# A two-layer graph network: four picked tiles per iteration in place of five, six in place of seven

### What is the reference?

```python
def layer0(x, row, col, edge_attr):              # edge_attr: 16 features
    h = concatenate([x[row], edge_attr], axis=1)
    h = maximum(h @ w1a + b1a, 0.0) @ w1b + b1b  # 96 hidden features
    agg = segment_sum(h, col) / maximum(count(col), 1.0)
    h2 = maximum(concatenate([x, agg], axis=1) @ w2a + b2a, 0.0)
    return h2 @ w2b + b2b
def layer1(x, row, col, edge_attr):              # edge_attr: 32 features
    m = relu(x[row] + edge_attr)
    return (1.0 + eps) * x + segment_sum(m, col)
h = maximum(layernorm(x), 0.0);  x = x + layer0(h, src, dst, edge_attr_16)
h = maximum(layernorm(x), 0.0);  x = x + layer1(h, src, dst, edge_attr_32)
```

### Which lines change?

The list of picks loses its entry for slot 3, tile 3, so that the second layer has six picks in an iteration. The first layer also leaves out slot 3, tile 4, and has four. The tiles that are no longer picked are gathered. Banks and row buffers of the picks are assigned anew, the preparation codes six rows for an iteration in place of seven, and the 32 contraction rows of an edge tile without a pick are set to zero once.

```diff
 PICK_TABLE = (Pick(0, 4, 1, 0), Pick(1, 4, 2, 1), Pick(1, 3, 0, 5), Pick(2, 4, 3, 2), Pick(3, 4, 4, 3),
-              Pick(3, 3, 5, 6), Pick(4, 4, 6, 4))
+              Pick(4, 4, 5, 4))
+UNPICKED_SLOT = 3
 PICK_ROWS = len(PICK_TABLE)
-LAYER_PICKS = ((tuple(pick for pick in PICK_TABLE if pick.tile == TILES - 1),) * 2,
+LAYER_PICKS = ((tuple(pick for pick in PICK_TABLE if pick.tile == TILES - 1 and pick.slot != UNPICKED_SLOT),) * 2,
                (PICK_TABLE, PICK_TABLE))
...
                         nc.vector.tensor_copy(by_place[:, :, SLOTS:PICK_ROWS],
-                                              sources_by_iter[:, :, 1:4:2, TILES - 2]).then_inc(division, 1)
+                                              sources_by_iter[:, :, 1:2, TILES - 2]).then_inc(division, 1)
...
                     nc.vector.memset(edges[64:PICK_ROW, :, 0:P], 1.0)
+                    nc.vector.memset(edges[PICK_ROW:P, :, 0:P], 0.0)
...
-                wide_home = [0, 1, 2, 0, 1] * 2
+                wide_home = [n % 3 for n in range(ROUND)]
             else:
                 LOOK, SELECT = 2, 1
-                pick_home = [0, 1, 2, 5, 6, 0, 1, 2, 5, 6, 0, 1, 2, 5]
+                pick_home = [0, 1, 2, 5, 0, 1, 2, 5, 0, 1, 2, 6]
...
-                        pe.wait_ge(picks_copied, picks_before(turn) + (picks_of(k, turn)[0] + ROUND + 1))
+                        for n in picks_of(k, turn):
+                            pe.wait_ge(picks_copied, picks_before(turn) + (n + ROUND + 1))
...
-                            nc.scalar.activation(message[k][:, TILES - 1, 0:row],
-                                                 bank[edge_home[k]][:, (TILES - 1) * H1:TILES * H1], ACT.Relu)
+                            if tiles < TILES:
+                                nc.scalar.activation(message[k][:, TILES - 1, 0:row],
+                                                     bank[edge_home[k]][:, (TILES - 1) * H1:TILES * H1], ACT.Relu)
```

### Where does the old version spend its time?

The page is one execution under the profiler, slowest core; times in us unless marked ns, Lnnn a source line. Parts: engine busy times, 40 slices in busy tenths (PEclk is TensorE's granted clock), DMA queues, the critical chain, the costliest instruction groups (busy, mean ns, idle before and its releaser), DMA issues. The chain is left out here.

```text
span 6149.2 us, 107195 instructions
## 1 busy us (share of the span) xinstructions
PE 5888.7 (96%) x32834; PEld 5057.4 (82%) x32835; DVE 3765.8 (61%) x9176; ACT 4365.4 (71%) x8711; POOL 4599.4 (75%) x4859
## 2 busy tenths in 40 slices
PE   7999999999999999999988999999999999999998
PEld 6887777777777777777777888888888888888887
DVE  6544444444444444444447777777777777777777
ACT  6766666666666666666656777777777777777776
POOL 6777777777777777777766777777777777777777
PEclk9999999999999999999998999999999999999999
DMA  4222222222222222222221222222222222222221
GB/s 123 66 65 66 68 66 66 65 65 65 66 67 66 66 65 65 65 67 67 66 49 45 53 53 53 47 53 53 53 49 50 53 53 52 47 53 53 53 49 45
DMA packets 331462, 367.43 MB, mean 60 GB/s; under 512 B 87161, under 2 KB 256536, under 8 KB 331166
## 3 DMA queue, kind: packets, MB, share of 16 engines
q0 software_dynamic: 152000, 160.05, 13.7%
q1 hardware_dynamic: 46276, 130.67, 6.5%
q10 hardware_dynamic: 133146, 76.25, 4.4%
HBM read 358.17 MB, written 8.46 MB: 60 GB/s over the span
## 5 line engine op out<-in xcount | busy, mean ns | idle before, releaser
L1036 PE MATMUL bank<-part_high,owner_hot 125*128 125x448 f32 (+1 forms) x10500 | 4002.7, 381 | 148.2 <-ACT owner_hot L1147 147.5
L1036 PE MATMUL bank<-part_low,owner_hot 125*128 125x448 f32 (+1 forms) x10500 | 3895.5, 371 | 0.0
L1007 POOL DMA_INDIRECT gathered<-projected_rows,indices x2500 | 2365.1, 946 | 768.6 <-issue 700.4
L1007 POOL DMA_INDIRECT gathered<-hidden_rows,indices x2250 | 2149.9, 956 | 696.7 <-issue 610.1
L1036 PEld LDWEIGHTS bank<-part_high,owner_hot 125*128 125x128 f32 x10500 | 1978.6, 188 | 362.3 <-ACT owner_hot L1147 162.1
L1036 PEld LDWEIGHTS bank<-part_low,owner_hot 125*128 125x128 f32 x10500 | 1977.4, 188 | 198.3 <-issue 0.2
L1142 ACT ACTIVATE owner_hot<-owner_in,minus_piece 125x256 fp32r<-125x256 f32 (+2 forms) x3948 | 1591.7, 484 | 36.6 <-PE bank L1036 10.0
L1147 ACT ACTIVATE owner_hot<-owner_hot 125x1792 fp32r<-125x1792 f32 (+1 forms) x750 | 1275.9, 1701 | 23.8
L1311 DVE TENSOR_TENSOR gathered<-gathered,bank 128x384 f32<-128x384 f32 x625 | 346.3, 554 | 1347.3 <-DMA gathered<-projected_rows,indices 1238.0
L1276 DVE SCALAR_TENSOR_TENSOR hidden<-window_f,places_now,bank 128x512 f32<-128x512 f32 x1500 | 1102.6, 735 | 100.8 <-PE bank L1036 100.6
L1165 ACT ACTIVATE messages<-bank 128x96 f32<-128x96 f32 x625 | 157.5, 252 | 938.7 <-DVE gathered L1311 932.2
(11 more groups left out here) (129 smaller groups left out, 2511.1 us busy)
## 6 DMA issues: line engine op xcount, KB each, us to landing
owner_in<-owner_rows SPq DMA_DIRECT2D x188, 448.0 KB
edges<-in_edge ACTq DMA_DIRECT2D x124, 400.0 KB
gathered<-projected_rows,indices POOLq DMA_INDIRECT x2500, 2.5
gathered<-hidden_rows,indices POOLq DMA_INDIRECT x2250, 2.4
hidden<-owner_rows SPq DMA_DIRECT2D x62, 448.0 KB, 3.5
edges<-in_edge ACTq DMA_DIRECT2D x124, 200.0 KB
projected_rows<-projected SPq DMA_DIRECT2D x25, 168.0 KB
sources<-in_src_cols SPq DMA_DIRECT2D x1, 1562.5 KB, 7.2
```

The lines of the kernel that those rows point to most:

```text
L1007: pool.indirect_dma_start(gathered_rows(k, row)[:, t, :], None, table, bass.IndirectOffsetOnAxis(ap=index(k, odd(turn))[:, t:t + 1], axis= ...
L1036: last = nc.tensor.matmul(bank[pick_home[home]][:, 0:PITCH * D].rearrange("p (f b) -> p f b", b=PITCH)[:, :, 0:rows.shape[2]], pick_hot(pi ...
```

### How long did it take before?

| | before |
|---|---|
| median of three runs | 6150.16 us |
| the profiled execution | 6151.47 us, span 6149.2 us |
| granted TensorE clock, mean | 0.993 |
| TensorE busy | 5888.7 us (96%) |
| GpSimd busy | 4599.4 us (75%) |
| ScalarE busy | 4365.4 us (71%) |
| VectorE busy | 3765.8 us (61%) |
| indirect DMAs issued, first and second layer | 2500 and 2250 |
| one-hot matmuls (line 1036) | 21,000 |

### Did it help?

Slower: a run takes 5.2% more time than it did.

The kernel after the change takes 6467.06 us (median of 8 runs, 6463.87 to 6471.46). The kernel before, timed again beside it, took 6150.43 us (8 runs). The ratio is 1.0515, with a 95% interval of 1.0503 to 1.0526: 317 us slower. The profiled execution took 6467.24 us, with a span of 6465.5 us.

The account below looks back on a forecast made before the run. The prediction took GpSimd's issuing of gathers, one every 1.25 us, to bound both layers: 6150 + 312 for 250 more gathers - 17 taken back gave about 6445 us, range 6425 to 6470.

Parts of the forecast that it names:

- GpSimd had no slack though it was shown as 75% busy: Both layers: the 0.30 us before each gather belongs to issuing, so gathers fill 5980 of the span's 6149 us.
- TensorE, 96% busy, would give next to nothing back: Both layers: 14 matmuls fewer per iteration only give TensorE slack; the 0.30 us gap is no wait they would shorten.
- The opposite reading: Both layers: TensorE paces GpSimd through pick counts, its 148 us one-hot waits vanish too; near 5950 us, faster at 0.05.
- 250 gathers at 1.25 us, +312 us: Both layers: one gather more in each of 125 iterations, at GpSimd's step of 1.25 us, adds 312 us.
- The 17 us taken back: Credit against the added gathers: 15 us of real waiting for picks in both layers, 2 us for shorter preparation.
- 19 and 21 us: First and second layer: gather time beyond the bare step of 1.246 and 1.256 us, the most that could come back.

### Why was the prediction right?

The prediction was 6445 us, with a range of 6425 to 6470, and slower at 0.93. The kernel came out at 6467.06 us, 317 us slower than before, inside the range, 3 us below its upper end.

**The main cause.** GpSimd issues the indirect DMAs of both layers back to back, one every 1.25 us, and that sets the time of both layers. The change adds one gather to each of the 125 iterations of each layer, 250 in all. Adding 250 gathers into an unused buffer, with every pick of the kernel before kept, cost 320.6 us (one run of 6458.85 against 6138.29 us on the same chip). Keeping the change's fewer picks and leaving out the gathers in their place, so that the rows of one tile of each iteration are missing, gave 6140.18 us, no different from the kernel before (ratio 1.0002, 0.9993 to 1.0012).

**GpSimd had no slack though it was shown as 75% busy: right.** The prediction read the 0.30 us of idle time ahead of every gather as part of issuing. The gathers with these gaps filled 5980 of 6149 us. After the change they fill 3289.8 + 3007.3 = 6297.1 of 6465.5 us, and the ordinary gap stays at 0.30 us. The Trainium skill, page "Perfetto Trace Analysis", section "What 'DMA-bound' means", has a kernel bound by the sequencer that issues its DMAs when that track is solid DMA slices. The trace agrees in kind, with a difference: here each slice of 0.95 us is followed by 0.30 us shown as idle, so the track isn't solid and is the limit all the same.

**TensorE, 96% busy, would give next to nothing back: right.** Leaving out half of the products of every pick took TensorE's busy time from about 5890 to 4419.7 us, and the kernel took 6131.09 us, 7 us less than the kernel before beside it. The opposite reading, with the gap as TensorE pacing GpSimd through the counts of picks and a time near 5950 us, is refuted by that run.

**250 gathers at 1.25 us, +312 us: right to 1.5%.** The two stretches of gathers grew by 156.5 and 160.7 us. In the second layer 8.6 us come from the gathers' own busy time beyond 125 more at the old mean (2278.0 - 2149.9 - 125 x 0.956 = 8.6 us); the mean rose from 956 to 959 ns. The two traces show which gathers these are. Those that ran beside both of VectorE's steps on a slot's messages took 1.02 us on the mean, all others 0.947, and their number rose from 283 to 396 (the last section has the rows). Whether VectorE slows them, and why more of them fall together with it after the change, no run tried.

**The 17 us taken back: the step that failed.** The prediction held 19 and 21 us to be more than the bare step of gathers, part of it real waiting for picks, and credited 15 us for it and 2 us for the shorter preparation. Real waiting was there, but little of it: one gap of 7.91 us and two of 0.98 and 0.91 us early in the second layer, 9.8 us in all, of which none was left when half of the products of every pick were left out. After the change 3.9 us of such gaps were left, so about 6 of the 15 us came back, and the 8.6 us of longer gathers in the same layer took more than that away. About half of the 19 and 21 us, by an estimate from the timeline, was the rounding of an ordinary gap of 0.304 us on the mean to 0.30, which grows with the number of gathers; the 469 gaps that the profile puts down to TensorE were of this kind, since the longest was 0.3 us. The preparation before the first gather shortened by 0.5 us. Without this term the sum would have been 6462 us, 5 us from the measurement. That the time still fell inside the range, by 3 us, owes something to luck: the range reached 8 us above that sum.

**The granted clock fell and cost nothing.** The mean went from 0.993 to 0.927. It is no part of the loss: with the fewer picks and without the additional gathers it was 0.936, at the time of before.

What stays open is what the 1.25 us consist of. The rows gathered are 96 floats wide in the first layer and 32 in the second, and the step in the kernel before is 3133.7 / 2500 = 1.253 us and 2846.6 / 2250 = 1.265 us, so it doesn't follow the bytes. Whether it is paid for an instruction or for each of its 128 rows was not tried.

### What carries over to other kernels?

Add up an engine's busy time and the small constant idle time ahead of each of its instructions before calling it slack: GpSimd at 75% set the time here, and TensorE at 96% did not. When work is moved between two ways of doing it, price the receiving engine by its step from start to start (here 1.25 us a gather), and look for that step where the other engine's load differs; if it is the same there, it is not a wait for that engine. A wait in the profile whose longest case equals the ordinary gap is a label and not slack to be won back; a real wait can stand under "issue", and its length gives it away (7.91 us against 0.30).

### What did the runs show of the hardware that was not expected?

TensorE worked at the lower of its two clock levels behind a short idle stretch, in a kernel in which it was busy for 86% of the span. This is one such place in the second layer of the kernel after, with the busy time of the engines in stretches of one or two microseconds (columns: busy us and count of PE, PEld, DVE, ACT and POOL; then granted clock, DMA share, GB/s):

```profile
5011.00:5012.00 1.00, 0.32 (x2) 0.00 (x0) 0.71 (x3) 0.97 (x3) 0.95 (x1) 1.00 0.10 16
5012.00:5014.00 2.00, 0.00 (x0) 0.00 (x0) 1.97 (x5) 2.00 (x1) 1.42 (x2) 1.00 0.08 12
5014.00:5015.00 1.00, 0.40 (x6) 0.40 (x6) 0.45 (x3) 0.55 (x2) 0.69 (x2) 1.00 0.04 9
5015.00:5016.00 1.00, 1.00 (x6) 0.86 (x5) 0.97 (x5) 0.34 (x1) 0.73 (x1) 0.77 0.09 16
5016.00:5017.00 1.00, 1.00 (x4) 0.87 (x4) 0.96 (x3) 1.00 (x4) 0.95 (x1) 0.50 0.10 16
5017.00:5018.00 1.00, 1.00 (x4) 0.89 (x3) 0.43 (x1) 1.00 (x3) 0.72 (x1) 0.50 0.07 15
5018.00:5019.00 1.00, 1.00 (x4) 0.89 (x3) 0.00 (x0) 0.97 (x4) 0.69 (x2) 0.52 0.06 8
5019.00:5020.00 1.00, 1.00 (x9) 0.90 (x9) 0.26 (x1) 1.00 (x1) 0.69 (x2) 1.00 0.07 9
```

TensorE idles for 3.28 us and then, with the idle stretch over, does its matmuls at the lower level of 1.2 GHz, from within the stretch that starts at 5015 to the end of the one that starts at 5018, before it is back at 2.4 GHz. The timeline of the same stretch shows what it waited for, and the price (start us, us, engine, instruction):

```profile
5011.74 2.44 ACT L1150 ACTIVATE owner_hot<-owner_hot 125x2688 fp32r<-125x2688 f32 x1
5011.95 0.33 DVE L1326 TENSOR_TENSOR messages<-bank,messages 128x160 f32<-128x160 f32 x1
...
5014.09 0.46 ACT L1163 ACTIVATE message_parts<-messages 128x320 fp32r<-128x320 f32 x1
...
5014.60 0.48 PE L1069 MATMUL bank<-onehot_r,message_parts 128*66 128x48 f32 x5 [3.28 <-ACT message_parts L1163]
...
5016.52 0.57 PE L1038 MATMUL bank<-part_low,owner_hot 125*128 125x448 f32 x1
...
5016.90 0.57 PE L1038 MATMUL bank<-part_high,owner_hot 125*128 125x448 f32 x1
...
5019.06 0.37 PE L1038 MATMUL bank<-part_high,owner_hot 125*128 125x448 f32 x1
...
5019.27 0.36 PE L1038 MATMUL bank<-part_low,owner_hot 125*128 125x448 f32 x1
```

The wait is for ScalarE: VectorE had the messages ready at 5012.28 us, but ScalarE was busy with one-hots for 2.44 us and took them up at 5014.09. At the lower level a matmul of 448 columns starts 0.38 us after the one before it in place of 0.21, and takes 0.57 us in place of 0.37. So the busy share after the change (86%) overstates what TensorE has to do: part of it is the same work at half speed. The chain that ended last named TensorE for 19% and GpSimd for 2% in a kernel whose time follows the count of GpSimd's instructions; it is no measure of who sets the pace of a pipeline in which each engine waits a little for the next.

The gathers of the second layer were longer beside certain work of VectorE. An example from the kernel after:

```profile
5000.89 1.06 POOL L1009 DMA_INDIRECT gathered<-hidden_rows,indices  x1 [0.30 <-issue]
...
5001.17 0.32 DVE L1322 TENSOR_SCALAR messages<-bank 128x160 int32<-128x160 int32 x1
5001.53 0.32 DVE L1326 TENSOR_TENSOR messages<-bank,messages 128x160 f32<-128x160 f32 x1
```

Over the whole layer, 396 of the 2375 gathers overlap each of these two steps by more than 0.2 us, and they took 1.024 us on the mean; the others took 0.947. In the kernel before it is 283 of 2250, at 1.020 us, and 0.947 for the others. This is a coincidence in two traces, not an experiment.
